# Attention rounds regrouped as scores, two transposes, values; values and keys stored by element, one core

### What is the reference?

```python
q, k, v = rope(xn @ W_q), rope(xn @ W_k), xn @ W_v      # 32 query heads, 8 key/value heads, D = 64
kb, vb = k.reshape(B, HKV, 16, 64 * D), v.reshape(B, HKV, 16, 64 * D)   # 16 blocks of 64 positions
kc, vc = kb @ W_ck, vb @ W_cv                           # the compressions: one key, one value per block
out_c = softmax(q kc^T / 8) vc                          # over 16 compressed blocks
out_s = softmax(q k^T / 8) v                            # over all 1024 positions
out_w = softmax(q k^T / 8, last 64 positions) v         # the window
out = (gates * [out_c, out_s, out_w]).sum() @ W_o
y = x + out * silu(mlp(xn))
```

### What was edited?

The diff does five things. It keeps the values in SBUF with the element of the head as the slow index and the token block and head as the fast ones (`v_by_d`), so that a compression's moving columns are adjacent and the values' stationary operand in attention is strided. It stores the rotated keys with the position within a block as the slow index and sorts them back when attention splits them (`key_high`, `key_low`). It runs both transposes of a round one after the other, then the values. It spreads the transposed halves over three PSUM banks and the values' sums over one (bank 6, in two halves). The scaling of the result, before by VectorE from PSUM, becomes a copy per half bank by VectorE (`take`) and a multiply on GpSimd.

```diff
@@ -111,6 +111,7 @@
     wk = [cut(f"wk{n}", W_K + 1024 * n, [KT, 2, 2, P], F32R) for n in range(2)]
     rot = cut("rot_sb", W_GU, [3, T])
     wcv = cut("wcv_sb", W_GU + 3072, [D, D])
+    v_by_d = v_all[:].rearrange("p t d -> p (t d)").rearrange("p (d t g) -> p d t g", t=TB, g=HKV)
     wck = cut("wck_sb", W_GU + 7168, [BS, D])
     wv = [cut(f"wv{n}", W_GU + 11264 + 1024 * n, [KT, HKV * D], F32R) for n in range(2)]
     kv_in = sem("kv_in")
@@ -687,7 +688,7 @@
                     pe.wait_ge(wcv_in, 32)
                     pe.wait_ge(v_done, TB)
                     for d in range(D):
-                        xs = v_all[:].rearrange("p t (g d) -> p g t d", d=D)[:, :, :, d]
+                        xs = v_by_d[:, d].rearrange("p t g -> p (t g)")
                         for r in range(2):
                             rows = slice(D * r, D * r + D)
                             ins = pe.matmul(ps[rows, 6, 0:P], wcv[rows, d, :], xs[rows], start=(d == 0), stop=(d == D - 1),
@@ -703,7 +704,7 @@
                             pe.transpose(ps[:, 6, P:2 * P], vct, ident[:]).then_inc(vc_turned, 1)
                         for b in range(B):
                             rows = slice(D * b, D * b + D)
-                            xs = kx[rows].rearrange("p g (n s) -> p (g n) s", s=BS)[:, :, s]
+                            xs = kx[rows].rearrange("p g (f s n) -> p (g f) s n", f=2, s=BS)[:, :, s]
                             w = wcp[rows, s].rearrange("p e i -> p (e i)")
                             ins = pe.matmul(ps[rows, 7, 0:P], w, xs, start=(s == 0), stop=(s == BS - 1), skip_group_check=True)
                     ins.then_inc(kc_ready, 1)
@@ -781,7 +782,11 @@
                         pool.wait_ge(stored[r % 4], 16 * (r // 4))
                     if r >= NK + 4:
                         pool.wait_ge(lt_ready, r - NK - 3)
-                    pool.tensor_tensor(ab[:, r % 4], tu[:, r % 2, 0], tu[:, r % 2, 1], ALU.add).then_inc(summed, 1)
+                    a0, a1, dst = tu[:, r % 2, 0], tu[:, r % 2, 1], ab[:, r % 4]
+                    if r < NK:
+                        a0, a1 = (x.rearrange("p e (n s) -> p e n s", s=BS) for x in (a0, a1))
+                        dst = dst.rearrange("p e (s n) -> p e n s", s=BS)
+                    pool.tensor_tensor(dst, a0, a1, ALU.add).then_inc(summed, 1)
 
                 def w_low(g):
                     pool.wait_ge(wqh_done, g + 1)
@@ -814,11 +819,9 @@
                     act.dma_start(wck[D * r:D * r + D], a["L0_attn_W_ck"].rearrange("(s d) n -> d s n", s=BS)).then_inc(wck_in, 16)
                 for t in range(TB):
                     act.wait_ge(v_ready, t + 1)
-                    if t == TB - 2:
-                        act.wait_ge(wvl_done, 1)
-                    act.activation(v_all[:, t, :], ps[:, 4 + t % 4, :], ACT.Copy).then_inc(v_done, 1)
+                    act.activation(v_by_d[:, :, t, :], ps[:, 4 + t % 4, :].rearrange("p (g d) -> p d g", d=D), ACT.Copy).then_inc(v_done, 1)
                 act.wait_ge(vc_ready, 1)
-                act.activation(vct, ps[:, 6, 0:P], ACT.Copy).then_inc(vct_done, 1)
+                act.activation(vct.rearrange("p (g t) -> p t g", t=TB), ps[:, 6, 0:P].rearrange("p (t g) -> p t g", g=HKV), ACT.Copy).then_inc(vct_done, 1)
 
                 def w_high(g):
                     act.wait_ge(wq_in[g % 2], 16 * (g // 2 + 1))
@@ -938,7 +941,7 @@
         NQ, NB, NR = NALL // 4, NALL // 8, NALL // 2
         LT = 10
         LV = LT + 4
-        TAIL = LV // 2 + 2
+        TAIL = LV // 2 + 3
         with ExitStack() as c:
 
             sb("room_of_qk", [P, 28 * 256 - H * D // P * DM], F32, c)
@@ -983,8 +986,10 @@
             r_in = [sem(f"r_in{n}", c) for n in range(2)]
             c_in = [sem(f"c_in{n}", c) for n in range(2)]
             t_ready = [sem(f"t_ready{n}", c) for n in range(2)]
-            t_free = [sem(f"t_free{n}", c) for n in range(2)]
+            t_taken0 = sem("t_taken0", c)
+            t_taken1 = [sem(f"t_taken1_{n}", c) for n in ("act", "dve")]
             pv_done = sem("pv_done", c)
+            taken = sem("taken", c)
             scaled = sem("scaled", c)
             o_ready = sem("o_ready", c)
             o_stored = [sem(f"o_stored{n}", c) for n in range(2)]
@@ -1006,6 +1011,10 @@
 
             def live(u):
                 return 0 <= u < NALL
+
+            def t_bank(v, half):
+
+                return (4, 5, 7)[(2 * v + half) % 3]
 
             @blk.sync
             def _(sp):
@@ -1046,7 +1055,7 @@
 
                 def load_r(y):
                     sp.wait_ge(r_stored[y % 2], 16 * (y // 2 + 1))
-                    need(sp, scaled, y - 1)
+                    need(sp, o_ready, y - 1)
                     for h in range(2):
                         n = 8 * (y % 4) + 4 * h
                         src = r_scr[y % 2, n:n + 4].rearrange("i b j -> (i b j)").unsqueeze(0).broadcast_to([D, CH])
@@ -1100,26 +1109,28 @@
                 def turn(v):
                     pe.wait_ge(comb, v + 1)
                     for half in range(2):
-                        need(pe, t_free[half], v)
+                        if half:
+                            need(pe, t_taken0, v)
+                        else:
+                            need(pe, t_taken1[v % 2], v // 2)
                         for cc in range(4 * half, 4 * half + 4):
-                            ins = pe.transpose(ps[:, 4 + half, (cc % 4) * P:(cc % 4 + 1) * P],
+                            ins = pe.transpose(ps[:, t_bank(v, half), (cc % 4) * P:(cc % 4 + 1) * P],
                                                prob[:, v % NU, cc * P:(cc + 1) * P], ident[:])
                         ins.then_inc(t_ready[half], 1)
 
                 def values(v):
 
                     q, first = v // 4, v % 4 == 0
-                    y = q // 2
                     g, b, _ = stage(v)
                     if first:
-                        for half in range(2):
-                            pe.wait_ge(t_free[half], 4 * q + 4)
-                        if q % 2 == 0:
-                            need(pe, scaled, y - 1)
+                        pe.wait_ge(t_taken0, 4 * q + 4)
+                        for n in range(2):
+                            pe.wait_ge(t_taken1[n], 2 * q + 2)
+                        need(pe, taken, q)
                     for cc in range(0 if first else 4, 4 if first else TJ):
                         for h in range(2):
-                            ins = pe.matmul(ps[D * h:D * h + D, 6 + y % 2, (q % 2) * 2 * P:(q % 2 + 1) * 2 * P],
-                                            v_all[:, TJ * b + cc, D * g:D * g + D], pt[:, q % 2, cc, h, :],
+                            ins = pe.matmul(ps[D * h:D * h + D, 6, (q % 2) * 2 * P:(q % 2 + 1) * 2 * P],
+                                            v_by_d[:, :, TJ * b + cc, g], pt[:, q % 2, cc, h, :],
                                             start=(cc == 0), stop=(cc == TJ - 1), skip_group_check=True)
                     if not first:
                         ins.then_inc(pv_done, 1)
@@ -1131,17 +1142,23 @@
                         score(u + 1)
                     if live(u - LT):
                         turn(u - LT)
+                        turn(u - LT + 1)
                     if live(u - LV):
                         values(u - LV)
-                    if live(u - LT):
-                        turn(u - LT + 1)
+
+            def by_block(ap):
+                return ap.rearrange("p (n s) -> p n s", s=BS)
+
+            def by_place(ap):
+
+                return ap.rearrange("p (s n) -> p n s", s=BS)
 
             def pt_view(v, half):
                 q = v // 4
                 return pt[:, q % 2, 4 * half:4 * half + 4, v % 2, (v // 2 % 2) * P:(v // 2 % 2 + 1) * P]
 
-            def t_view(half):
-                return ps[:, 4 + half, :].rearrange("p (c k) -> p c k", c=4)
+            def t_view(v, half):
+                return ps[:, t_bank(v, half), :].rearrange("p (c k) -> p c k", c=4)
 
             @blk.scalar
             def _(act):
@@ -1157,7 +1174,7 @@
                     if v % 4 == 0:
                         need(act, pv_done, v // 4 - 1)
                     act.wait_ge(t_ready[half], v + 1)
-                    act.activation(pt_view(v, half), t_view(half), ACT.Copy).then_inc(t_free[half], 1)
+                    act.activation(pt_view(v, half), t_view(v, half), ACT.Copy).then_inc(t_taken1[0] if half else t_taken0, 1)
 
                 def q_high(y):
                     act.wait_ge(qf_in[y % 2], 64 * (y // 2 + 1))
@@ -1167,7 +1184,7 @@
                 def key_high(z):
                     act.wait_ge(k_in[z % 2], 32 * (z // 2 + 1))
                     need(act, s_ready, 32 * (z - 1))
-                    act.activation(k_hi[:, z % 2], kf[:, z % 2], ACT.Copy).then_inc(k_high, 1)
+                    act.activation(by_block(k_hi[:, z % 2]), by_place(kf[:, z % 2]), ACT.Copy).then_inc(k_high, 1)
 
                 q_high(0)
                 key_high(0)
@@ -1178,11 +1195,10 @@
```

(33 more changed lines are left out.)

### Where does the old version spend its time?

One profiled execution on the slowest core, in us unless ns is written; L12 is line 12 of the kernel. 1 busy time (PEld: TensorE's weight loads), 2 busy tenths in 40 slices (PEclk: granted clock), 3 DMA queues, 4 the chain that ended last, 5 costly groups with the idle time before them and its releaser, 6 DMA issues. The chain is left out here.

```text
span 2211.4 us, 39882 instructions
## 1 busy us (share of the span) xinstructions
PE 2121.3 (96%) x14945; PEld 1548.2 (70%) x14945; DVE 1717.5 (78%) x2692; ACT 1407.6 (64%) x2482; POOL 1097.9 (50%) x1367
## 2 busy tenths in 40 slices
PE   5799998999977999999999999999999999999988
PEld 5688886777754666666666666666666666666667
DVE  8777775078857888888888888888888888888555
ACT  2344442023336887888887878787878788888543
POOL 1000003144425766666766666667676666666400
PEclk7999999999997999999999999999999999999999
DMA  4000009225441221212222212121212121211265
GB/s 119 1 1 1 1 1 216 57 100 186 181 183 57 64 64 64 68 59 68 64 64 64 64 64 69 59 70 62 67 61 68 59 74 54 74 54 60 76 201 184
DMA packets 118255, 171.58 MB, mean 78 GB/s; under 512 B 34096, under 2 KB 44720, under 8 KB 117936
## 3 DMA queue, kind: packets, MB, share of 16 engines
q1 hardware_dynamic: 101136, 150.16, 21.6%
q10 hardware_dynamic: 16928, 18.88, 2.7%
HBM read 111.25 MB, written 57.74 MB: 76 GB/s over the span
## 5 line engine op out<-in xcount | busy, mean ns | idle before, releaser
L1210 DVE TENSOR_REDUCE nmax<-ps 128x1 f32<-128x1024 f32 x512 | 623.1, 1217 | 61.1 <-PE ps L1097 55.3
L1160 ACT ACTIVATE pt<-ps 128x512 f32<-128x512 f32 x768 | 461.8, 602 | 219.1 <-PE ps L1105 211.3
L1152 ACT ACTIVATE prob<-ps,nmax 128x1024 f32<-128x1024 f32 x512 | 571.9, 1117 | 9.9 <-DVE wl L1213 9.6
L1105 PEld LDWEIGHTS ps<-ident_sb,prob 128*128 128x128 f32 x4096 | 439.5, 141 | 194.4 <-issue 155.5
L1105 PE MATMUL ps<-ident_sb,prob 128*128 128x128 f32 x4096 | 561.6, 280 | 3.7 <-ACT pt L1160 3.7
L1121 PE MATMUL ps<-pt,v_all 128*64 128x256 f32 x4096 | 498.3, 385 | 0.9 <-DVE pt L1234 0.9
L1097 PE MATMUL ps<-k_hi,qa 64*128 64x512 f32 x2048 | 395.9, 422 | 24.1 <-POOL k_lo L1305 14.9
L1121 PEld LDWEIGHTS ps<-pt,v_all 128*64 128x64 f32 x4096 | 271.8, 136 | 154.3 <-issue 42.5
L784 POOL TENSOR_TENSOR rope_ab<-rope_tu 128x1024 f32<-128x1024 f32 x40 | 95.6, 2392 | 451.3 <-DVE rope_tu L881 450.3
L1234 DVE COPY pt<-ps 128x512 f32<-128x512 f32 x256 | 177.0, 691 | 162.0 <-PE ps L1105 161.9
L1292 POOL TENSOR_TENSOR prob<-prob,wl 128x192 f32<-128x192 f32 (+1 forms) x512 | 279.0, 578 | 10.0
(11 more groups left out here) (139 smaller groups left out, 2935.2 us busy)
## 6 DMA issues: line engine op xcount, KB each, us to landing
qf<-q_scr SPq DMA_DIRECT2D x256, 128.0 KB, 2.8
q_scr<-rope_ab SPq DMA_DIRECT2D x32, 512.0 KB, 3.1
c_scr<-c_st ACTq DMA_DIRECT2D x32, 512.0 KB, 2.7
c_sb<-c_scr SPq DMA_DIRECT2D x64, 256.0 KB, 2.8
r_sb<-r_scr SPq DMA_DIRECT2D x128, 128.0 KB, 2.9
o_scr<-o_t SPq DMA_DIRECT2D x64, 256.0 KB, 2.0
o<-o_scr SPq DMA_DIRECT2D x64, 256.0 KB, 3.0
k_scr<-rope_ab SPq DMA_DIRECT2D x8, 512.0 KB, 7.2
```

Source lines behind the costliest of these rows:

```text
L1105: ins = pe.transpose(ps[:, 4 + half, (cc % 4) * P:(cc % 4 + 1) * P], prob[:, v % NU, cc * P:(cc + 1) * P], ident[:])
L1152: act.activation(prob[:, u % NU], ps[:, s0:s0 + 2, :].rearrange("p a n -> p (a n)"), ACT.Exp, bias=nmax[:, u % NU:u % NU + 1], accum_out=s ...
L1160: act.activation(pt_view(v, half), t_view(half), ACT.Copy).then_inc(t_free[half], 1)
L1210: dve.tensor_reduce(nmax[:, u % NU:u % NU + 1], src, X, ALU.max, negate=True).then_inc(max_done, 1)
```

### How fast was the old version?

| what | value |
|---|---|
| median of the runs | 2216.47 us |
| the profiled execution's own time | 2213.16 us |
| its span | 2211.4 us |
| TensorE busy, mean granted clock | 2121.3 us (96%), 0.981 |
| VectorE / ScalarE / GpSimd busy | 1717.5 / 1407.6 / 1097.9 us |
| 900 to 1700 us: TensorE busy, granted clock | 800.00 of 800.00 us, 1.00 |
| 900 to 1700 us: VectorE / ScalarE / GpSimd busy | 685.60 / 647.78 / 551.91 us |
| 394.8 to 450.8 us (the compressions): TensorE busy | 55.93 of 56.00 us |

### Faster or slower?

The kernel now needs 1.3% less time.

The change makes the kernel faster: 2188.7 us (2186.47 to 2191.28) against 2216.2 us (the kernel before, with one run more than above), a ratio of 0.9874, interval 0.9857 to 0.9891. The profiled execution has a span of 2184.7 us, with the clock granted at 0.979 of full speed, against 0.981 before.

A forecast was written before the change was run, and what follows sets the result against it. The prediction took TensorE to set the pace in attention and compressions. From 2216 us it took 30 (attention, net) and 22 (compressions) and added 5 (strided copies, tail round): 2169 us, range 2140 to 2228.

The forecast's parts named there:

- the compressions: Key and value compressions: with adjacent moving columns instead of 256 bytes apart, 22 of 56 us saved, unless weight loads bound them.
- The regrouped attention rounds: Attention, three blocks a round instead of four: 43 us saved, 13 us given back in waiting, net gain 30 us.
- the strided loads: Attention's values block: weight loads 512 bytes apart might no longer hide, 51 us or more, about 2,225 us; chance of slower 0.21.
- the seam: Attention round: two transpose blocks side by side save one pause in weight loads, 0.17 us a round, 43 us.
- the wait: Attention's fourth half block of transposes waits for ScalarE's copy to free its bank: 0.05 us a round, 13 us.
- the strided copies and the tail: Copies with strided access and one more tail round: a cost of about 5 us.

### Why was the prediction right in its range and wrong in its parts?

The forecast was 2169 us within 2140 to 2228, and faster; 2188.7 us was measured, in the range and 20 us above the likeliest value. The main cause of the gain is the compressions alone: with the moving columns adjacent they take 28 us instead of 56, and the 27.0 us by which the output phase starts earlier are all of the gain. The regrouped attention rounds, from which the forecast took 30 us net, gave nothing: 5.521 us a round against 5.513. That the sum came as near as it did is partly luck. Its terms were 31 us too favourable (22 for the strided loads, 5 for the seam, 4 for the wait) and 10 us too cautious (5 for the compressions, 5 for the strided copies and the tail).

- *Putting two transpose blocks side by side saves one seam, the pause in the weight loads between two blocks: 0.17 us a round, 43 us.* Right, a little smaller: with the wait all but gone, in the run with the shorter copy below, the two blocks take 1.90 us against 2.048 before, 0.15 us a round, about 38 us over 256 rounds.
- *The two blocks are four half blocks, and the fourth, which reuses the first one's bank, waits some 0.05 us for ScalarE's copy of the first, 13 us.* Right in mechanism: in every round read the fourth half block starts some 0.05 us after that copy ends, and the two blocks last about 0.067 us longer for it in the mean, 17 us. With that copy cut to half its columns they last 1.899 us instead of 1.964 and the kernel took 2170.3 us, 18 us less.
- *The strided stationary operand of the values was a way to lose 51 us or more if its weight loads no longer hid, for 2,225 us in all (its own terms make 2220), and cost nothing in the sum.* This is the step that failed. It treated the loads as hidden or not hidden. A strided load takes 225 ns instead of 136, and in the run of the block it still costs nothing, every pair of loads 0.216 us after the one before, as in the old kernel; but between the first three pairs of a block 0.086 us a round are lost, 22 us. The likely reason is that these loads have no matmul of their own block to hide behind yet; that reason is read from the spacing and not tested. That the stride is what costs is shown: with the values' layout put back alone the values block fell from 1.964 to 1.878 us, the value compression went back from 14 to 28 us, and the kernel took 2180.8 us.
- *Columns 256 bytes apart halve the rate, and adjacent ones bring 22 of the compressions' 56 us.* Right in kind, too small: 27. Time per record fell from 0.109 to 0.055 us, so weight loads set no bound above that. The 256 bytes hold for the keys; the values' moving columns stood 2048 bytes apart, at the same rate.
- *Strided copies and a further tail round cost about 5 us.* Too much: seam, wait and strided loads alone sum to 1 us more, and the whole stretch from the compressions to the output phase took 0.1 us less. What shows is about 1 us at the end: the output phase starts 6.1 us after the start of the last value matmul, where it was 5.0.

The account closes: 2216.2 - 27 (compressions) - 38 (seam) + 17 (wait) + 22 (strided loads) = 2190 us, against 2188.7. With the stride and the wait both taken away a round took 5.368 us and the kernel 2162.5 us, with the slow value compression in it. With only the layouts, in the old order of the round, it took 2209.4 us. No run has the keys' layout, the third bank or the scaling on GpSimd by itself; the account leaves them nothing to explain. One limit of this proof: the shorter copy leaves out work and relieves ScalarE as well, so the size of the wait is shown, but not an edit that keeps the whole copy and loses the wait; that wasn't tried.

The Trainium skill, page "SBUF — State Buffer", section "Door 1: The DMA port swizzle", says that accesses to the same 16-byte line of SBUF run at full rate and that each access that crosses to a new line pays. The trace agrees for reads with one float per line: 0.109 against 0.055 us per record for the moving operand, 225 against 136 ns for the stationary one. For writes it hardly does: a GpSimd sum that writes its elements 32 bytes apart takes 1% longer, as the last section shows, and the measurement decides.

### What carries over to other kernels?

A layout that serves one stage must be priced in every stage that reads the same tensor: here it saved 14 us in 128 matmuls of the value compression and cost 22 us in 256 rounds of attention, while for the keys, which are sorted back by ScalarE and GpSimd on the way, no such loss showed. A load that hides in the run of a block is still seen at the block's head, so price the first loads times the number of blocks. And when blocks are merged, count how soon the first buffer must be free again: the seam saved is given back where a copy of 0.60 us doesn't fit in the time until its bank is needed again.

### What did the runs show of the hardware?

A moving operand need not be adjacent throughout to stream at the full rate. After the change the values' 128 columns are adjacent and the keys' come in sixteen runs of eight (32 bytes), 2048 bytes from run to run; both take 0.055 us a record. Before it the values' columns stood 2048 bytes apart and the keys' 256, and both took 0.109.

Strided reads from SBUF cost on ScalarE and GpSimd too; strided writes cost next to nothing in the two places here. The split of the keys reads its input 32 bytes apart after the change (ScalarE, then GpSimd; duration ns min/median/max, first and last start us):

```profile
L1187 ACT ACTIVATE k_hi<-kf x16: 1133/1245/1256, 637.6 to 1928.2; 128x512 fp32r<-128x512 f32 x16
...
L1324 POOL TENSOR_TENSOR k_lo<-kf,k_hi x16: 1512/1620/1639, 640.0 to 1939.7; 128x512 fp32r<-128x512 f32 x16
```

The same two before:

```profile
L1170 ACT ACTIVATE k_hi<-kf x16: 630/657/658, 664.9 to 1954.6; 128x512 fp32r<-128x512 f32 x16
...
L1305 POOL TENSOR_TENSOR k_lo<-kf,k_hi x16: 1260/1284/1295, 667.0 to 1966.4; 128x512 fp32r<-128x512 f32 x16
```

ScalarE takes 1245 ns instead of 657, GpSimd 1620 instead of 1284. The sum that ends the rotation writes its result 32 bytes apart in eight of its forty executions (those of the keys), after:

```profile
L789 POOL TENSOR_TENSOR rope_ab<-rope_tu x40: 2354/2391/2437, 356.2 to 611.3; 128x1024 f32<-128x1024 f32 x40
```

and before:

```profile
L784 POOL TENSOR_TENSOR rope_ab<-rope_tu x40: 2355/2392/2414, 355.6 to 638.4; 128x1024 f32<-128x1024 f32 x40
```

The eight take 2428 ns in the mean against 2405 before, the slowest 2437. ScalarE's copy of the values out of PSUM, which now reads PSUM 256 bytes apart and writes runs of eight elements, has a median of 598 ns in both kernels. Another limit of these two instructions may hide the cost of their writes; no run tells.
